# Edge lists written once in slot order, fetched four slots at a time, with a slot count of their own

## What was changed

The destination lists and edge lists of all tiles are copied once, in the prologue, to two new arrays in slot order, in chunks of eight slots; SyncE does this between the stores of the rows, and each chunk waits for the chunk before it. The copy runs over the ends of the tiles, and a shared slot is kept once. Each layer then fetches the lists of four slots by two transfers, into list buffers of eight slots; the ring of gathered rows stays at four slots. Freed slots are counted by `slot_done`, one count per slot and not per pass: the first pass of a tile adds its counts in a loop behind `activate`, and first and last passes signal TensorE by counts of their own. The scratch tile of `uv` moves into `region`, and `small` is halved.

```diff
 RING = 4
+LISTS = 2 * RING
 LEAST = 5
-CTL = 9
+BATCH = 4
+CHUNK = 8
+CTL = 10
...
+SLOTS_MAX = EP // SLOT + LISTS
+TOTAL_MAX = NT * SLOTS_MAX
...
+        row_lists = nc.dram_tensor("row_lists", ((TOTAL_MAX + 2 * CHUNK) * SLOT * 2,), I32).ap()
+        dst_lists = nc.dram_tensor("dst_lists", ((TOTAL_MAX + 2 * CHUNK) * SLOT,), U16).ap()
...
-        meta = sb("meta", [P, RING, CH, 2], I32)
-        dstb = sb("dstb", [P, RING, SLOT], U16)
+        meta = sb("meta", [P, LISTS, CH, 2], I32)
+        dstb = sb("dstb", [P, LISTS, SLOT], U16)
...
-        AHEAD = RING
+        AHEAD = LISTS
...
+        def tile_passes(eng, T):
+
+            row = ctl[0:1, bass.ds(T, 1), 2:9].rearrange("a b c -> a (b c)")
+            _, values = nc.values_load_multi_w_load_instructions(row, engines=[eng.engine], min_val=0, max_val=TOTAL_MAX)
+            return values
...
+            def keep(at, edge):
+
+                at = nc.s_assert_within(at, 0, TOTAL_MAX, skip_runtime_bounds_check_because="the slots of all tiles are no more")
+                edge = nc.s_assert_within(edge, 0, EP - CHUNK * SLOT,
+                                          skip_runtime_bounds_check_because="the padding holds a chunk beyond the slots of a tile")
+                sp.dma_start(row_lists[bass.ds(at * (2 * SLOT), CHUNK * SLOT * 2)].rearrange("(q f) -> q f", q=16),
+                             a["edges"][bass.ds(2 * edge, CHUNK * SLOT * 2)].rearrange("(q f) -> q f", q=16)).then_inc(chunk_in, 16)
+                sp.dma_start(dst_lists[bass.ds(at * SLOT, CHUNK * SLOT)].rearrange("(q f) -> q f", q=16),
+                             dst16_d[bass.ds(edge, CHUNK * SLOT)].rearrange("(q f) -> q f", q=16)).then_inc(chunk_in, 16)
+
+            def keep_lists(T):
+
+                chunk, start, unshared, last, _, first = tile_loads(sp, T)
+                with sp.Fori(chunk, chunk + (last - unshared) // CHUNK + 1) as c:
+                    g = unshared + (c - chunk) * CHUNK
+                    sp.wait_ge(chunk_in, 32 * c + 32)
+                    sp.sem_inc(slot_taken, 1)
+                    keep(g, start + (g - first) * SLOT)
+
+            sp.wait_ge(ctl_in, 16)
+            sp.wait_ge(d16_out, 16)
+            keep(0, 0)
             first_store(0, 0)
+            keep_lists(0)
             with sp.Fori(0, NT // 2) as i:
                 first_store(2 * i + 1, 1)
+                keep_lists(2 * i + 1)
                 first_store(2 * i + 2, 0)
-            sp.wait_ge(ctl_in, 16)
-
-            sp.wait_ge(d16_out, 16)
+                keep_lists(2 * i + 2)
+            chunk, start, unshared, last, _, first = tile_loads(sp, NT - 1)
+            chunks_end = chunk + (last - unshared) // CHUNK + 1
+            with sp.Fori(chunk, chunks_end) as c:
+                sp.wait_ge(chunk_in, 32 * c + 64)
+                sp.sem_inc(slot_taken, 1)
+            keep(last + 1, start + (last + 1 - first) * SLOT)
+            with sp.Fori(chunk, chunks_end) as c:
+                sp.wait_ge(chunk_in, 32 * c + 96)
+                sp.sem_inc(slot_taken, 1)
+            rounds = ring_rounds(sp)
...
-                with sp.Fori(0, NT) as T:
-                    start, unshared, last, shift, first = tile_loads(sp, T)
-                    with sp.Fori(unshared, last + 1) as g:
-                        edge = edges_of(g, start, first)
-                        r = g % RING
-
-                        sp.wait_ge(msg_ready[l], g + shift)
-                        sp.sem_inc(slot_taken, 1)
-                        sp.dma_start(meta[:, bass.ds(r, 1), :, :].rearrange("p a c w -> p (a c w)"),
-                                     a["edges"][bass.ds(2 * edge, SLOT * 2)].rearrange("(p f) -> p f", p=P)).then_inc(meta_in[l], 16)
-                        sp.dma_start(dstb[:, bass.ds(r, 1), :].rearrange("p a e -> p (a e)"),
-                                     dst16_d[bass.ds(edge, SLOT)].rearrange("(a e) -> a e", a=1).to_broadcast([P, SLOT])
-                                     ).then_inc(dst_in[l], 16)
-                        landed = sp.snap(16 * g)
-                        sp.wait_ge(meta_in[l], landed)
-                        sp.wait_ge(dst_in[l], landed)
-                        sp.sem_inc(meta_ready[l], 1)
-
-                sp.sem_inc(meta_ready[l], 1)
+                def load_batch(b):
+
+                    half = (b % 2) * BATCH
+                    sp.dma_start(meta[:, bass.ds(half, BATCH), :, :].rearrange("p s c w -> p s (c w)"),
+                                 row_lists[bass.ds(b * (BATCH * SLOT * 2), BATCH * SLOT * 2)].rearrange("(s p f) -> p s f", s=BATCH, p=P)
+                                 ).then_inc(meta_in[l], 16)
+                    sp.dma_start(dstb[:, bass.ds(half, BATCH), :].rearrange("p s e -> p (s e)"),
+                                 dst_lists[bass.ds(b * (BATCH * SLOT), BATCH * SLOT)].rearrange("(a e) -> a e", a=1).to_broadcast([P, BATCH * SLOT])
+                                 ).then_inc(dst_in[l], 16)
+
+                sp.wait_ge(slot_done[l], BATCH - 1)
+                load_batch(0)
+                sp.wait_ge(meta_in[l], 16)
+                sp.wait_ge(dst_in[l], 16)
+                sp.sem_inc(list_ready[l], BATCH - 1)
+                with sp.Fori(1, LISTS // BATCH * rounds + 1) as b:
+                    sp.wait_ge(slot_done[l], BATCH * b + (BATCH - 1))
+                    sp.sem_inc(batch_taken, 1)
+                    load_batch(b)
+                    landed = sp.snap(16 * b + 16)
+                    sp.wait_ge(meta_in[l], landed)
+                    sp.wait_ge(dst_in[l], landed)
+                    sp.sem_inc(list_ready[l], BATCH)
...
-                pool.wait_ge(meta_ready[l], 1)
+                            gather_row(0, 0, c, seg_rows[l])
+                pool.wait_ge(list_ready[l], 1)
+                pool.wait_ge(slot_done[l], AHEAD)
                 for c in range(CH):
-                    gather_row(1, c, slot_in[l][1])
+                    gather_row(1, 1, c, slot_in[l][1])
                 with pool.Fori(0, rounds) as i:
-                    for j in range(RING):
-                        before, r = (j + 1) % RING, (j + 2) % RING
-                        pool.wait_ge(meta_ready[l], RING * i + j + 2)
+                    for j in range(LISTS):
+                        m, before, r = (j + 2) % LISTS, (j + 1) % RING, (j + 2) % RING
+                        if m % BATCH == 0:
+                            pool.wait_ge(list_ready[l], LISTS * i + j + 2)
+                            pool.sem_inc(round_taken, 1)
+                        pool.wait_ge(slot_done[l], LISTS * i + (j + 2 + AHEAD - RING))
                         pool.sem_inc(round_taken, 1)
                         for c in range(CH):
-                            gather_row(r, c, slot_in[l][r])
+                            gather_row(m, r, c, slot_in[l][r])
                             if c + 2 == CH:
-                                announce(before, i + 1)
-                announce(1, rounds + 1)
+                                announce(before, 2 * i + j // RING + 1)
+                announce(1, 2 * rounds + 1)
...
-                dve.sem_inc(msg_ready[l], AHEAD)
+                dve.sem_inc(slot_done[l], AHEAD)
...
-                    dve_v.tensor_scalar(selT[:], dstb[:, bass.ds(g % RING, 1), :].rearrange("p a e -> p (a e)"),
+                    dve.wait_ge(list_ready[l], g)
+                    dve_v.tensor_scalar(selT[:], dstb[:, bass.ds(g % LISTS, 1), :].rearrange("p a e -> p (a e)"),
                                         node[:, bass.ds(T, 1)], None, ALU.is_equal).then_inc(done, 1)
...
-                    last, shift, first, end1, end2, g_next = tile_slots(dve, T)
+                    unshared, last, shift, first, end1, end2, g_next = tile_passes(dve, T)
                     n_first = dve.snap(first + shift)
                     logits(T, first, n_first, first + 1, T, True)
                     if previous is not None:
                         divide(previous)
-                    messages(first, n_first)
+                    messages(first, n_first, tile_first[l])
                     if previous is not None:
                         activate(previous)
+                        dve.sem_inc(tile_opened, 1)
+                        with dve.Fori(unshared, first + 2):
+                            dve.sem_inc(slot_done[l], 1)
+                    else:
+                        dve.drain()
+                        dve.sem_inc(slot_done[l], 1)
                     after(0)
                     for part, (begin, end) in enumerate(((first + 1, end1), (end1, end2), (end2, last))):
                         with dve.Fori(begin, end) as g:
                             n = dve.snap(g + shift)
                             logits(T, g, n, g + 1, T)
-                            messages(g, n)
+                            messages(g, n, slot_done[l])
                         after(1 + part)
                     n_last = dve.snap(last + shift)
```

(112 more changed lines are left out.)

1 line of the change is left out of this document (removed).

## The computation

```python
def _gat_layer(x, W, al, ar, b, src, dst, apply_act):
    h = (x @ W).reshape(N_NODES, HEADS, HEAD_DIM)
    el = jnp.einsum('nhd,hd->nh', h, al)
    er = jnp.einsum('nhd,hd->nh', h, ar)
    e = jax.nn.leaky_relu(el[src] + er[dst], negative_slope=NEG_SLOPE_ATTN)
    m = jax.ops.segment_max(e, dst, num_segments=N_NODES)
    ex = jnp.exp(e - m[dst])
    s = jax.ops.segment_sum(ex, dst, num_segments=N_NODES)
    msg = h[src] * (ex / s[dst])[:, :, None]
    out = jax.ops.segment_sum(msg, dst, num_segments=N_NODES) + b.reshape(1, HEADS, HEAD_DIM)
    ...
xn = _layernorm(x, axis=-1)
x = x + _L0_gnn_ref(xn, src, dst, ...) + _L0_mix_ref(xn[None], ...)[0]
x = x + _L0_ffn_ref(_layernorm(x, axis=-1)[None], ...)[0]
```

## Baseline

| | us |
|---|---|
| median of 3 runs | 8275.18 |
| the profiled execution's own time | 8259.09 |
| its span in the profile | 8257.3 |
| TensorE matmul busy (share of the span) | 5909.7 (72%) |
| VectorE busy | 4802.3 (58%) |
| GpSimd busy | 4596.1 (56%) |
| ScalarE busy | 1962.4 (24%) |
| indirect gathers, 4,716 of 974 ns | 4595.0 |
| aggregating matmuls, 10,560 of 504 ns | 3646.6 |
| share of 16 DMA engines' span: gathers' queue, SyncE's queue | 31.7%, 10.2% |

### One profiled run, no edit

The page is one execution under the profiler, slowest core; times in us unless marked ns, Lnnn a source line. Parts: engine busy times, 40 slices in busy tenths (PEclk is TensorE's granted clock), DMA queues, the critical chain, the costliest instruction groups (busy, mean ns, idle before and its releaser), DMA issues.

```text
span 8257.3 us, 136817 instructions
## 1 busy us (share of the span) xinstructions
PE 5909.7 (72%) x28326; PEld 4603.9 (56%) x28327; DVE 4802.3 (58%) x10758; ACT 1962.4 (24%) x5913; POOL 4596.1 (56%) x4723
## 2 busy tenths in 40 slices
PE   3666666677665666666666656677778888888889
PEld 2444444555444444444455544456666777777778
DVE  4555656666665566666666665555555555555554
ACT  2000111111110000011111100023344445555555
POOL 0777666666656676666556547665544443333331
PEclk9667778888887677777777776689999999999999
DMA  4555545555544554544444445444433332222221
GB/s 164 137 129 131 133 127 130 130 132 127 127 122 115 125 130 129 128 129 123 117 117 119 115 96 132 124 111 106 100 92 86 84 77 74 74 72 68 68 66 39
DMA packets 638572, 909.78 MB, mean 110 GB/s; under 512 B 271425, under 2 KB 484554, under 8 KB 638410
## 3 DMA queue, kind: packets, MB, share of 16 engines
q0 software_dynamic: 226368, 676.39, 31.7%
q1 hardware_dynamic: 369546, 192.99, 10.2%
q10 hardware_dynamic: 42624, 40.02, 1.5%
HBM read 868.05 MB, written 40.87 MB: 110 GB/s over the span
## 4 chain that ended last, share of the span: by engine, by line
PE 50%; DVEq 18%; DVE 14%; issue 10%; DMA 3%; POOL 2%; ACT 2%; SPq 1%; ACTq 0%; POOLq 0%
PE bank L1256 33%; PE bank L1182 8%; DVEq L957 6%; DVE msg L974 6%; PE bank L1193 6%; DVEq L238 3%; DVE sel L967 3%; DVEq L993 2%; POOL gat L355 2%; DMA dstb<-dst_d 2%; DVEq L1021 1%; DVE region L1036 1%; PE bank L1136 1%; ACT L468 1%; PE bank L1301 1%
## 5 line engine op out<-in xcount | busy, mean ns | idle before, releaser
L355 POOL DMA_INDIRECT gat<-table,meta x4716 | 4595.0, 974 | 3571.9 <-SPq L337 2215.6
L1256 PE MATMUL bank<-msg,sel 128*128 128x264 f32 x10560 | 3646.6, 504 | 1806.6 <-DVE msg L974 1802.2
L1256 PEld LDWEIGHTS bank<-msg,sel 128*128 128x128 f32 x10560 | 2442.1, 243 | 2429.4 <-DVE msg L974 1951.0
L974 DVE TENSOR_TENSOR msg<-gat,bank 128x1056 f32<-128x1056 f32 x1320 | 1646.1, 1247 | 591.5 <-ACT bank L475 591.5
L967 DVE TENSOR_TENSOR sel<-iota_t,meta 128x512 f32<-128x512 f32 x1320 | 912.2, 691 | 1176.7 <-PE bank L1256 1150.0
L473 ACT ACTIVATE ex<-lg 128x32 f32<-128x32 f32 x1320 | 299.0, 227 | 4868.8 <-DVE lg L961 4854.2
L1182 PEld LDWEIGHTS bank<-xT,w 128*128 128x128 f32 x6272 | 778.0, 198 | 28.9 <-issue 10.7
L1182 PE MATMUL bank<-xT,w 128*128 128x128 f32 x6272 | 791.2, 282 | 0.0
L956 DVE TENSOR_REDUCE lg<-bank 128x64 f32<-128x192 f32 x1320 | 464.0, 352 | 543.1 <-issue 407.1
L1193 PE MATMUL bank<-w,region 128*128 128x256 f32 x3136 | 746.9, 381 | 0.0
L1228 PEld LDWEIGHTS bank<-uvb,selT 128*128 128x128 bf16 x5292 | 349.6, 107 | 590.6 <-DVE selT L945 242.4
(11 more groups left out here) (185 smaller groups left out, 2563.9 us busy)
## 6 DMA issues: line engine op xcount, KB each, us to landing
dstb<-dst_d SPq DMA_DIRECT2D x1179, 128.0 KB
gat<-table,meta POOLq DMA_INDIRECT x4716
meta<-in_edges SPq DMA_DIRECT2D x1179, 4.0 KB
table<-hrow ACTq DMA_DIRECT2D x98, 140.0 KB
w<-in_W SPq DMA_DIRECT2D x2, 4096.0 KB
table<-hrow SPq DMA_DIRECT2D x49, 140.0 KB, 1.8
region<-xnT_d ACTq DMA_DIRECT2D x50, 128.0 KB
region<-qT_d ACTq DMA_DIRECT2D x50, 128.0 KB, 3.3
```

The costliest lines, as they stand in the source:

```text
L355: pool.indirect_dma_start(gat[:, r, c, :], None, table[l], bass.IndirectOffsetOnAxis(meta[:, r, c, 0:1].bitcast(U32), 0)).then_inc(s_done, 16)
L974: dve_v.tensor_tensor(msg[:].rearrange("p c (h d) -> p c h d", h=H), rows_of(g)[:, :, 0:MSG].rearrange("p c (h d) -> p c h d", h=H), ex_p. ...
L1256: last = pe.matmul(acc[:, 0:MSG], sel[:, c, :], msg[:, c, :], start=False, stop=False)
```

## A guess before measuring

It took the edge passes to be bound by TensorE and VectorE handing each slot back and forth, and layer 2 by the experts' matmuls. Sum: 8275 - 200 + 225 + 60 = 8360 us; likeliest 8350 us, range 8170 to 8470.

## Timing with the edit

New time over old: 1.0489, so slower.

| | before | after |
|---|---|---|
| median us (8 runs each) | 8278.56 | 8688.16 |
| the profiled execution's own time, us | 8259.09 | 8709.49 |
| its span, us | 8257.3 | 8707.5 |
| first gather starts, us into the span | 204.1 | 510.6 |
| aggregating matmul, mean ns | 504 | 510 |

The changed kernel takes 1.0489 times as long, 95% interval 1.0478 to 1.0501, which is 410 us more. The spans of the two profiled executions lie 450 us apart; 40 us of that is the spread of single executions around the medians.

The account below looks back on a forecast made before the run.

Parts of the forecast that it names:

- a gain of 200 us from earlier gathers: Edge passes, mostly layer 0: fetching lists four slots at a time, well ahead, takes list latency off the path, saving 200 us.
- 225 us for the prologue: Prologue, SyncE's queue: control row readings and chunk copies add 225 us, all ahead of the first gather.
- 60 us for the openings of tiles: 147 tile openings on VectorE: one more value read and a short counting loop, about 0.4 us each, 60 us.
- 113 us for the tiles' control rows: Prologue: SyncE reads one control row per tile, estimated at 2.3 us each for 49 tiles, 113 us.
- 175 us for some 70 chunks: Prologue: SyncE copies lists in some 70 chunks of two transfers, about 2.5 us a chunk, 175 us.
- 60 us hidden behind waits that were there already: Prologue: about 60 us of SyncE's added reading and copying is hidden, and is taken off its cost.
- The strongest way to the other side: Prologue costs 100 us, openings 30, layers 0 and 1 regain about 320: 8085 us; faster by over 0.3% had chance 0.25.

## Review

### Why the prediction was wrong

The forecast was slower, 8350 us in a range up to 8470; the measured median is 8688.16 us. The direction was right, and three terms of its sum failed by different amounts: a gain of 200 us from earlier gathers, 225 us for the prologue and 60 us for the openings of tiles.

**The main cause of the measured outcome is SyncE's per-tile copying of the lists in the prologue.** With one straight copy in its place, and everything else as changed, the kernel took 8400.46 us, 131.6 us above the kernel before on the same chip: some 280 of the 410 us are gone. In the traces the start of layer 0 had moved from 198.7 to 497.7 us, and the straight copy brought it back to 207.3 us. The prediction had this mechanism: 113 us for the tiles' control rows and 175 us for some 70 chunks, less 60 us hidden behind waits that were there already, 225 us in all where the traces show 299. Little could hide: in this stretch SyncE waited for ScalarE only 26.3 us in the kernel before, and 0.5 us after. And the reading cost more: reading the row and running the loop with no copy at all made the kernel 145 us longer than the straight copy alone (8545.32 us), some 170 us with what did hide, where 113 had been put. The row itself was priced about rightly (107 us of the chain for 50 readings, 2.1 us each against 2.3), but the loop's bounds and the division by the chunk's size were left out. The other 154 of the 299 us are the copies with their addresses and waits, where 175 had been put. A tile with one chunk took 7.06 us in all where two stores alone had taken 1.83 us. Where a tile has many chunks, each waits for the one before: in the first tile one followed the other every 3.3 us, and about 2 us of that was the landing of the copy:

```profile
103.11 1.97 DMA dst_lists<-dst_d
106.38 2.05 DMA dst_lists<-dst_d
109.74 2.11 DMA dst_lists<-dst_d
```

The Trainium skill's page "DMA: Bandwidth & Descriptors" (Anatomy of one DMA — SWDGE (gpsimd) path) puts the fixed part of a transfer issued by GpSimd at about 2.0 us whatever its size. These copies are issued by SyncE, which that figure does not cover; the 1.97 to 2.11 us here for 8 KB are of the same size.

**The step that failed is the gain of 200 us**, by which the prediction took VectorE's 164.5 us of idle time behind the gathers, and somewhat more, as time of the kernel. The idle time did go, to 22.6 us. But no layer became shorter: they took 65.3, 43.9 and 42.0 us more (37.1, 34.2 and 31.2 us with the straight copy). While VectorE waits for a gather, TensorE is still adding up the slot before, and VectorE must wait for that too before it writes the next selection matrix. What it no longer waits for the gather it waits for the aggregation: +163.9 us there against -141.9 us here. One pass of the kernel before shows the two waits one behind the other:

```profile
242.10 0.22 DVE L959 TENSOR_TENSOR lg<-gat,lg 128x64 f32<-128x64 f32 x1 [0.46 <-POOLq L362]
242.40 0.19 DVE L961 TENSOR_TENSOR lg<-lg 128x32 f32<-128x32 f32 x1
242.67 0.35 DVE L945 TENSOR_SCALAR selT<-dstb,kc 128x512 bf16 x1
244.78 0.69 DVE L967 TENSOR_TENSOR sel<-iota_t,meta 128x512 f32<-128x512 f32 x1 [1.76 <-PE bank L1256]
```

Had the gather come 0.46 us sooner and the aggregation ended when it did, the 1.76 us would have been 2.22 us. The runs agree: holding the gathers of the kernel with the straight copy back until 122.3 us of this idle time returned left the time where it was (1.0173 of the kernel before against 1.0163, intervals of 0.4%, some 45 us for the difference), and in the kernel before, 1534.4 us more of it cost 567 us. Here small waits behind the gather were free within that interval, and large ones cost a part. What the landing of the lists alone was worth no run tells.

**The openings**, where VectorE reads one control value more and counts freed slots in a loop each time it comes to a new tile, had been put at 60 us, 0.4 us for each of 147. The traces show 0.53 us with the straight copy (7.85 to 8.38 us), which is 78 us, and doing what was added there twice cost 95 us more, from 8400.46 to 8495.13 us. The mechanism was right and the size somewhat low. The Trainium skill's page "Runtime: NRT & Kernel Launch" (Instruction fetch mechanics) gives about 200 ns for each register that a load fills, told there of loads from HBM; the load of six, seven and eight values, from SBUF, took 1.41, 1.63 and 1.85 us here, 0.22 us a value, which agrees.

So the sum with measured terms is some 280 us for the per-tile copying, 9 for what the straight copy still adds to the prologue, 0 for the gathers and 80 to 95 for the openings, 370 to 385 of 410 us. The other 25 to 40 us are open, and about as large as the interval of such a run. Much of them seems to lie in layer 2: it was 31.2 us longer with the straight copy, but doubling an opening's addition cost only 12.4 us there. The aggregating matmuls were also a little slower (506 ns with the straight copy, 504 before: 22 us of busy time); whether that is cause or consequence is not shown. The transfers of four slots and slots freed late at an opening (GpSimd waits 1377.2 us for that count) were not tried apart; a kernel with a shorter opening, six values and a branch, was as fast as with seven and the loop (8399.74 us), so the layers' extra time is not all accounted for by what an opening reads and counts.

The strongest way to the other side, 8085 us, needed the prologue's additions to cost 100 us and the gathers' and lists' 320 us in the chain to come back. The chain of the layers did lose them, and TensorE's aggregation filled the gap, from 35.0% to 40.0% in layer 0.

### What to carry to other kernels

Shortening an engine's idle time behind one producer gains nothing where the engine then waits, in the same pass, for something that ends no sooner; read the wait that follows before counting a stall as a gain. Work that is moved out of a loop into a prologue has to fit the queue that runs there: here 49 tiles of some 7 us on one sequencer cost some 280 us, and the waits that they removed gave back nothing that could be measured. Price scalar control flow by a measured stretch from one issue to the next, and not by the sum of the instructions that one remembers.

### What was not expected of the hardware

In the prologue the granted TensorE clock fell along with TensorE's activity. From the windows view (busy us and count of each engine, granted clock, DMA share, GB/s), before and after:

```profile
94.00:204.00 110.00, 77.28 (x299) 44.12 (x298) 31.51 (x71) 44.33 (x199) 0.00 (x0) 0.93 0.37 125
```

```profile
94.00:510.00 416.00, 134.15 (x300) 71.74 (x300) 31.92 (x72) 42.12 (x199) 0.00 (x0) 0.52 0.13 41
```

The same 300 matmuls were busy 134.15 us at a mean clock of 0.52 of full speed, near the lower of the two levels (1.2 of 2.4 GHz), and 77.28 us at 0.93 (299 of them recorded); before, TensorE was busy 70% of the stretch, after, 32%. It can have cost little here: in the chain of that stretch TensorE's matmuls hold 1.1%.
